# A four-layer decoder stack on one core: row maxima of the next couple ahead of this couple's score block

## What was changed

In each of the four rounds the two calls change places in TensorE's list. The lists of the other engines, the semaphores and the buffers are the same.

```diff
                     c, n = g * PAIRS + i, i * PLACES
-                    scores(c, 0)
                     if c + 1 < COUPLES:
                         row_max(c + 1, 1)
+                    scores(c, 0)
                     if c + 2 < COUPLES:
                         k_proj(c + 2)
                     fill.upto(n)
-                    scores(c, 1)
                     if c + 1 < COUPLES:
                         row_max(c + 1, 2)
+                    scores(c, 1)
                     if c >= 1:
                         weighted(c - 1, 2)
                         denominators(c - 1)
...
                     if c + 2 < COUPLES:
                         q_proj(c + 2)
-                    scores(c, 2)
                     if c + 1 < COUPLES:
                         row_max(c + 1, 3)
+                    scores(c, 2)
                     fill.upto(n + 2)
                     if c + 1 < COUPLES:
                         values(c + 1)
                         turn_max(c + 1)
-                    scores(c, 3)
                     if c + 2 < COUPLES:
                         row_max(c + 2, 0)
+                    scores(c, 3)
                     weighted(c, 0)
                     weighted(c, 1)
```

## The program it belongs to

```python
x = cross_attention(layer_norm(x, ln1_g, ln1_b), layer_norm(x, ln1_g, ln1_b), wq1, wk1, wv1, wo1, bo1) + x

def cross_attention(x, ctx, wq, wk, wv, wo, bo):
    ...
    sim = jnp.einsum('bihd,bjhd->bhij', q, k) * SCALE
    attn = jax.nn.softmax(sim, axis=-1)
    out = jnp.einsum('bhij,bjhd->bihd', attn, v).reshape(b, n, H * DH)
    return out @ wo.T + bo
```

## Baseline

| | before |
|---|---|
| median of 3 runs | 1094.5 us (1090.08 to 1094.68) |
| the profiled execution | 1091.77 us, span 1090.0 us |
| TensorE products (PE) busy | 1029.0 us, 94% |
| VectorE (DVE) busy | 671.2 us, 62% |
| GpSimd (POOL) busy | 566.3 us, 52% |
| ScalarE (ACT) busy | 550.1 us, 50% |
| mean granted TensorE clock | 0.989 |
| share of TensorE in the chain that ended last | 74% |

### Its profile

How to read it: one execution, slowest core, us unless ns; L and a number is a source line. 1 busy time by engine, 2 the same in 40 slices (tenths; PEclk the granted TensorE clock), 3 DMA queues, 4 the chain that set the end, 5 groups by cost and what they waited for, 6 DMA issues and landing times.

```text
span 1090.0 us, 16394 instructions
## 1 busy us (share of the span) xinstructions
PE 1029.0 (94%) x6308; PEld 588.8 (54%) x6308; DVE 671.2 (62%) x1402; ACT 550.1 (50%) x782; POOL 566.3 (52%) x476
## 2 busy tenths in 40 slices
PE   8899988899999999999999999999999999999978
PEld 3554554445565555555546655454554566555535
DVE  3865651667555675666765667666676655856452
ACT  3465545345564556544565545654356554554323
POOL 5323333256564756566565647567474656563521
PEclk9999999899999999999999999999999999999999
DMA  3230101000012000011001200000000000000000
GB/s 88 69 112 25 54 1 39 2 1 1 19 50 69 1 1 2 1 39 40 1 1 37 69 1 2 1 1 2 1 1 2 29 1 1 1 1 10 1 1 10
DMA packets 14077, 21.34 MB, mean 20 GB/s; under 512 B 1840, under 2 KB 11664, under 8 KB 13328
## 3 DMA queue, kind: packets, MB, share of 16 engines
q1 hardware_dynamic: 12848, 19.77, 6.1%
q10 hardware_dynamic: 1056, 0.52, 0.2%
q0 software_dynamic: 96, 0.00, 0.0%
HBM read 17.67 MB, written 0.52 MB: 17 GB/s over the span
## 4 chain that ended last, share of the span: by engine, by line
PE 74%; DVE 11%; ACT 7%; issue 4%; POOL 4%; DMA 0%; SPq 0%; POOLq 0%; DVEq 0%; ACTq 0%
PE ps L1941 14%; PE ps L1927 12%; PE ps L1892 3%; PE ps L1601 3%; PE ps L1906 3%; PE ps L1930 3%; PE ps L1863 2%; PE ps L1958 2%; PE ps L1677 2%; ACT xhat L652 2%; PE ps L1738 2%; PE ps L1701 2%; PE ps L1658 2%; PE ps L1469 2%; PE ps L1705 2%
## 5 line engine op out<-in xcount | busy, mean ns | idle before, releaser
L1271 DVE TENSOR_REDUCE mcol<-ps 128x2 f32<-128x1024 f32 x192 | 233.9, 1218 | 148.5 <-PE ps L1906 147.5
L899 ACT ACTIVATE room<-ps 128x1024 f32<-128x1024 f32 x192 | 196.6, 1024 | 189.2 <-PE ps L1930 188.9
L579 POOL TENSOR_TENSOR Psum<-Psum,room 128x1024 f32<-128x1024 f32 x94 | 222.8, 2370 | 18.9 <-ACT room L899 9.6
L1941 PE MATMUL ps<-room,V 128*64 128x512 f32 x768 | 196.3, 611 | 0.0
L1927 PE MATMUL ps<-QK 64*128 64x512 f32 x1152 | 185.8, 427 | 2.2 <-ACT room L899 2.2
L587 POOL TENSOR_TENSOR room<-O_l,spread 128x512 f32<-128x512 f32 x47 | 60.1, 1278 | 237.6 <-issue 178.3
L1927 PEld LDWEIGHTS ps<-QK 64*128 64x128 f32 x1152 | 93.8, 185 | 80.2 <-issue 57.6
L575 POOL TENSOR_TENSOR Psum<-room 128x1024 f32<-128x1024 f32 x48 | 113.8, 2371 | 21.3 <-ACT room L899 21.3
L1941 PEld LDWEIGHTS ps<-room,V 128*64 128x64 f32 x768 | 42.3, 135 | 76.2 <-issue 75.1
L1906 PE MATMUL ps<-QK 64*128 64x512 f32 x384 | 78.1, 400 | 4.7 <-DVE QM L1275 4.1
L1288 DVE RECIPROCAL Lc<-O_l 32x8 f32<-32x8 f32 x384 | 74.8, 195 | 12.1
(11 more groups left out here) (239 smaller groups left out, 1711.5 us busy)
## 6 DMA issues: line engine op xcount, KB each, us to landing
wraw<-in_w_attn SPq DMA_DIRECT2D x3, 1024.0 KB, 6.1
wx<-in_w_cross SPq DMA_DIRECT2D x3, 1024.0 KB, 7.4
room<-in_w_attn SPq DMA_DIRECT2D x3, 1024.0 KB, 5.9
wc<-in_w_ctx SPq DMA_DIRECT2D x3, 768.0 KB, 5.3
wf<-in_w_ff SPq DMA_DIRECT2D x3, 768.0 KB, 5.8
QK<-hTl SPq DMA_DIRECT2D x32, 64.0 KB, 2.0
wqk<-in_w_qk SPq DMA_DIRECT2D x8, 129.0 KB, 2.2
wf<-in_w SPq DMA_DIRECT2D x1, 768.0 KB, 7.4
```

Of the source, the lines that this page charges most:

```text
L579: ins = pool.tensor_tensor(Psum[:, :, :], Psum[:, :, :], Pt[:, c % 2, s, :, :], ALU.add)
L899: act.activation(Pt[:, c % 2, s, :, :], ps[:, S0:S0 + 2, :], ACT.Exp, scale=SCALE).then_inc(s_exp, 1)
L1271: dve.tensor_reduce(mcol[:, :, t], ps[:, M0:M0 + 2, :], X, ALU.max, negate=True).then_inc(d_max, 1)
L1941: mm = pe.matmul(ps[own, O_BANK, :], V[:, c % 2, s, own], Pt[:, c % 2, s, e, :], start=s == 0, stop=s == TB - 1)
```

## Expected

TensorE was taken to bound the couples loop, busy 796.96 of 825 us. QM waits of 44 and 5 us, less 4.1 and 3 us, gave 42 us on 1094.5: 1136 us, range 1124 to 1145.

## Measured

New time over old: 1.0448, so slower.

| | before | after |
|---|---|---|
| median of 4 runs | 1092.29 us (1088.84 to 1094.68) | 1140.93 us (1139.31 to 1142.75) |
| ratio, 95% interval | | 1.0448 [1.0423, 1.0473] |
| span of the profiled execution | 1090.0 us | 1137.6 us |
| TensorE products busy | 1029.0 us | 1030.5 us |
| mean granted TensorE clock | 0.989 | 0.989 |

A forecast was written before the change was run, and what follows sets the result against it.

The forecast's parts named there:

- The cause: Behind the turn before round 3, the next row-maximum product would wait for VectorE's QM build, formerly hidden by a score block.
- Its size: Wait for QM at the turns: 0.94 us at 47 turns, 44 us, plus 5 us where VectorE comes late.
- The step that failed: In the cycle of rounds, distances between row-maximum products stay the same, so reductions have as long as before; no time added.
- What was to be given back: Value products' wait for the query rests: 3 of 13.0 us would go, since the other engines catch up meanwhile.
- a starting time: Whole kernel before the change: the forecast added its sum of 42 us to 1094.5 us.
- The rival: Earlier maxima let VectorE run ahead; waits of 13.0 and 4.1 us go: 1089 us. Chances 0.04 faster, 0.06 within half a per cent.

## Looking back

### Why the prediction was right, and which step failed

The forecast was 1136 us, 1124 to 1145, and slower with a chance of 0.90; the kernel took 1140.93 us, 1.0448 times [1.0423, 1.0473] the time before.

- **The cause.** The forecast said that the product of the row maxima, issued right behind the turn of the maxima, would wait for VectorE to read the turned values out of the bank that both use. That is the main cause: TensorE waited 45.4 us for that build (QM) in place of 4.1 us. Exchanging only this one pair of calls gave 1133.26 us from 1092.36; putting only this pair back gave 1100.21 us; and with all four pairs exchanged but the maxima turned into another, empty bank, the kernel took 1096.08 us and the wait was gone. The Trainium skill's page "PSUM — Partial Sum Buffer" (section "PSUM bank collisions raise a hardware error") asks for semaphores by bank and quadrant rather than by address. Here the product also overwrites the columns in which the turned values lie, so the wait would be needed by address as well. No run here shows what happens without one; the runs show what such a wait costs and that another bank takes it away.
- **Its size.** The forecast reckoned 0.94 us for each of 47 turns and 5 us more for some five couples in which VectorE comes late, 49 us in all. The trace shows 42 waits of 0.87 us and 5 of 1.76 us, 45.3 us. The change acts on 46 turns: the one ahead of the loop waited 0.87 us before it too, and the last turn of the loop has no such product behind it. The forecast also counted from where the score block had begun, 0.07 us before the turn's own row ends; the list of waits counts from that end.
- **The step that failed.** The forecast said that the work between one row-maximum product and the next stays the same sum, so that the reductions have as long as before, and put nothing in its sum for them. In the cycle of rounds the distance on TensorE did stay, but the reduction doesn't start with its product: where a half's last rows are added, VectorE has 1.93 us of its own work ahead of the reduction. That work used to begin with the score block, before the product; now it begins with the product, and the next product waits 0.94 to 0.98 us in five places. At the loop's start, outside the cycle, the score block between the first two products went, for 1.3 us. So the wait for the reductions rose from 0.6 to 6.7 us. With three exchanged pairs, all but the one behind the turn, the kernel took 1100.21 us in place of 1092.36 and this wait was 8.0 us longer; 2.1 us of it are five waits that the stop at the turn otherwise covers. That VectorE's work ahead of the reduction is the cause is read from the timelines; no run moved it alone.
- **What was to be given back.** The forecast let the value products' wait for the query rests shrink by 3 us, because the other engines would catch up while TensorE stood still. It went from 13.0 to 12.9 us, so this estimate failed too. That wait ends a chain which TensorE itself starts with the query products. In TensorE's list these and the value products both stand ahead of the turn, so no stop falls between them and start and end move alike.
- **The sum.** 41.3 us for QM, 6.1 for the reductions and -0.1 for the query rests are 47.3 us, beside 47.6 between the spans; the forecast had 42. That the time lies inside the range is partly luck. The reductions (6.1 us) and the query rests (2.9 us) were missed in one direction, and would by themselves have taken 1136 us to 1145, the end of the range. The larger count for QM (49 in place of 45.3 us) and a starting time 2.2 us too high (1094.5 us, where the median is now 1092.29) went the other way. The rival, in which idle time that was there already pays for the build (1089 us), didn't come: no other wait shrank by more than 1.2 us.

### What to carry to other kernels

When calls of the engine that sets the time change places, sum the work between each pair of its instructions that another engine's answer connects: a transpose and the next write of its bank need something as long as the reader's work between them, here 1.2 us from the start of the turn to the product it lets through. Sum it on the other engine's list as well, since what stands there ahead of the answer can start earlier or later than the product does. If such a distance has to go, another empty bank may do what the order did: here that brought 44.8 of 48.6 us back. And look for what a stop covers before you count on its removal: without the stop at the turn, five waits of about 0.41 us for VectorE came out that the stop had hidden.

### What the runs showed of the hardware

The time of a product went with its place and not with its line. A stretch here is a run of the products of lines 1906, 1927 and 1930, which have the same shapes, one behind the other. Before, line 1906 stood behind a score block, with a median of 393 ns, and the six score products had a mean of 427 ns; after, line 1906 led, with a median of 494 ns, and the score products behind it had a mean of 395 ns. The busy time of line 1906 rose by 18.4 us (78.1 to 96.5) and that of line 1927 fell by 16.8 us (185.8 to 169.0), while TensorE's whole busy time grew by 1.5 us. With the pair behind the turn alone put back, line 1906 showed both times in one run: about 0.4 us in 41 of the 46 places behind a score block, and about 0.5 us in nearly all the others. So about 0.1 us belongs to whichever product comes first in a stretch; read by line alone it would look like a slower product. What it is made of was not tried.
